# A DLRM tower on one core: every field of the first tile gathered, the last two tiles unpacked, each compare in four instructions

**Trace summary.** How to read it: one execution, slowest core, us unless ns; L and a number is a source line. 1 busy time by engine, 2 the same in 40 slices (tenths; PEclk the granted TensorE clock), 3 DMA queues, 4 the chain that set the end, 5 groups by cost and what they waited for, 6 DMA issues and landing times.

```text
span 643.0 us, 29009 instructions
## 1 busy us (share of the span) xinstructions
PE 544.4 (85%) x13088; PEld 495.6 (77%) x13088; DVE 290.5 (45%) x671; ACT 260.8 (41%) x749; POOL 447.4 (70%) x455
## 2 busy tenths in 40 slices
PE   2656799999999999989898889888998989893787
PEld 1655689898989888878887878787887888782787
DVE  3664265454545454543534453543534454422340
ACT  2443344444454544443434344442433544422441
POOL 6777587777777777777777777777777777775000
PEclk9888999999999999999999999998999999978795
DMA  6673234343434343434334343434334343553000
GB/s 179 214 260 100 78 97 114 110 113 110 120 110 113 108 115 104 120 100 122 104 111 113 101 118 102 112 103 114 107 105 116 107 116 103 157 193 96 2 3 1
DMA packets 31357, 71.89 MB, mean 112 GB/s; under 512 B 10873, under 2 KB 15618, under 8 KB 30978
## 3 DMA queue, kind: packets, MB, share of 16 engines
q0 software_dynamic: 21504, 58.75, 32.2%
q1 hardware_dynamic: 9586, 11.27, 5.8%
q10 hardware_dynamic: 144, 0.01, 0.0%
HBM read 69.06 MB, written 0.01 MB: 107 GB/s over the span
## 4 chain that ended last, share of the span: by engine, by line
PE 55%; POOL 18%; issue 11%; DMA 6%; DVE 5%; ACT 3%; SPq 2%; DVEq 0%; ACTq 0%
POOL emb L301 18%; PE pick_ps L353 17%; PE tr_ps L315 12%; PE gram_ps L336 12%; PE mlp_ps L368 7%; DMA emb<-tables,rows 5%; PE mlp_ps L384 3%; PE mlp_ps L376 3%; SPq L278 2%; DVE rest L466 1%; DVE hot L454 1%; DVE parts L468 1%; PE mlp_ps L391 1%; ACT dots L236 1%; DVE xt L221 1%
## 5 line engine op out<-in xcount | busy, mean ns | idle before, releaser
L301 POOL DMA_INDIRECT emb<-tables,rows x448 | 446.6, 997 | 143.0 <-issue 127.1
L221 DVE COPY xt<-tr_ps 128x256 f32<-128x256 f32 x224 | 84.6, 419 | 303.9 <-PE tr_ps L315 299.3
L353 PE MATMUL pick_ps<-hot,parts 128*128 128x128 bf16 x3072 | 191.9, 224 | 20.1 <-ACT xt L536 10.6
L353 PEld LDWEIGHTS pick_ps<-hot,parts 128*128 128x128 bf16 x3072 | 181.9, 100 | 25.0 <-issue 15.2
L315 PE MATMUL tr_ps<-ident,emb 128*128 128x128 f32 x896 | 138.5, 284 | 47.7 <-DMA emb<-tables,rows 23.7
L221 ACT COPY xt<-tr_ps 128x256 f32<-128x256 f32 x224 | 72.6, 378 | 188.5 <-PE tr_ps L315 188.0
L315 PEld LDWEIGHTS tr_ps<-ident,emb 128*128 128x128 f32 x896 | 100.7, 144 | 57.8 <-issue 42.9
L336 PE MATMUL gram_ps<-xt 128*32 128x32 f32 x8192 | 124.0, 202 | 12.0 <-issue 8.5
L336 PEld LDWEIGHTS gram_ps<-xt 128*32 128x32 f32 x8192 | 101.0, 112 | 42.3 <-issue 37.9
L536 ACT COPY xt<-pick_ps 128x256 f32<-128x256 f32 x64 | 39.4, 615 | 141.6 <-PE pick_ps L353 131.2
L236 DVE COPY dots<-gram_ps 32x64 f32<-32x64 f32 (+1 forms) x264 | 69.2, 262 | 18.8 <-PE gram_ps L336 15.3
(11 more groups left out here) (23 smaller groups left out, 114.0 us busy)
## 6 DMA issues: line engine op xcount, KB each, us to landing
emb<-tables,rows POOLq DMA_INDIRECT x448
stage<-picked SPq DMA_DIRECT2D x8, 512.0 KB, 4.2
want<-picked_ids SPq DMA_DIRECT2D x16, 128.0 KB
parts<-w_last SPq DMA_DIRECT2D x1, 2048.0 KB, 9.5
w_sb<-w SPq DMA_DIRECT2D x1, 1024.0 KB, 7.0
w_sb<-w SPq DMA_DIRECT2D x1, 512.0 KB, 7.7
out<-y SPq DMA_DIRECT2D x16, 0.5 KB
dots<-low SPq DMA_DIRECT2D x15, 7.5 KB
```

Source lines behind the costliest of these rows:

```text
L221: last = copy(xt[:, :, b0:b0 + ns, f0:f0 + nf], src)
L301: nc.gpsimd.indirect_dma_start(out=emb[:, g % RING, :], out_offset=None, in_=tables, in_offset=bass.IndirectOffsetOnAxis(ap=rows[:, g:g + ...
L353: last = nc.tensor.matmul(pick_ps[:, h, :], parts[:, i, f, v, h * P:(h + 1) * P], hot[:, n % 2, v, :], start=(v == 0 and i == 0), stop=(v ...
```

**Old kernel.**

- measured, median of 3: 648.61 us (645.28 to 649.73)
- the profiled execution: 644.83 us, span 643.0 us
- busy PE / DVE / ACT / POOL: 544.4 / 290.5 / 260.8 / 447.4 us
- granted clock, 222 to 342 us / 562 to 582 / 622 to 643: 1.00 / 0.75 / 0.61
- first gather starts: 3.37 us
- gathers issued after 559 us, mean: 945 ns

**Computes.**

```python
e = jnp.stack([tbl_f[ids[:, f]] for f in range(32)], axis=1)   # 2048 x 32 x 256
dots = jnp.einsum('bnd,bmd->bnm', e, e)
z = dots[:, iu, ju]                       # pairs i < j: 496 per sample
h = jnp.concatenate([z, dense_ctx], axis=1)                    # 2048 x 512
h = jnp.maximum(h @ W_top1 + b_top1, 0.0)                      # 512
h = jnp.maximum(h @ W_top2 + b_top2, 0.0)                      # 256
y = h @ W_top3                                                 # 2048 x 1
```

**Patch.** Tile 0 gathers all 32 fields (32 gathers, in eight spans of four fields for each 32 samples), so picks are made for tiles 1 to 15 alone, tile 1's in tile 0. Tiles 14 and 15 are not packed: each field's 32 products go to `wide`, eight blocks, with one weight tensor for both; layer 1 of tile 15 takes all its samples at once, and layers 1 and 2 of tile 14 move within tile 15. The compare of a pick becomes four instructions on a quarter each. Products of tile 15 lag by two pairs, both shares of a step together. The fields that are picked number four in both kernels.

```diff
 SPANS = TILE_WIDE + [(s0, f0, P // FG, FG) for s0 in range(0, P, P // FG) for f0 in range(G % FG, G, FG)]
+FIRST_SPANS = [(s0, f0, P // FG, FG) for s0 in range(0, P, P // FG) for f0 in range(0, NF, FG)]
...
+LAST_LAG = 2
 HOT_LEAD = 3
-FIRST_PICK_AT = [3, 6, 9, 11]
-SPLIT_AT = [0, 3, 6, 9]
+HOT_CUTS = 4
+SPLIT_AT = [0, 4, 8, 12]
+FIRST_PICK_AT = [4, 8, 12, 15]
 PICK_AT = [4, 6, 9, 11]
 LAYER1_AT = {0: [0], 1: [1], 2: [2, 3]}
 LAYER2_AT = 5
 LAYER3_AT = 7
-EARLY_LAYER1_AT = {9: [0], 10: [1], 11: [2, 3]}
+PLAIN_LAYER1_AT = [9, 10, 11, 12]
+PLAIN_LAYER2_AT = 13
 
...
-    NQ = NG // PAIR
+    NG = NGF + (NT - 1) * NGT
+    NQ = -(-NG // PAIR)
     LAST = NT - 1
     assert DH == 2 and DENSE == HALF and HALF == 16 and KH == 4 and NB2 == 2 and SS == P // FG
...
-        return [(t + 1, PICK_AT.index(i))] if t + 1 < NT and i in PICK_AT else []
+        at = PICK_AT if t else FIRST_PICK_AT
+        return [(t + 1, at.index(i))] if t + 1 < NT and i in at else []
 
     pick_order = [(first_pair(t) + i, u, f) for t in range(NT) for i in range(len(pairs_of(t))) for u, f in picks_due(t, i)]
     pick_number = {(t, f): n for n, (_, t, f) in enumerate(pick_order)}
...
+            if plain(t):
+                for jj in range(P // Q):
+                    lo = 1 if jj == 0 else 0
+                    last = copy(wide[Q * jj:Q * jj + Q, t % 2, lo:NJP, here], src[:, NJP * jj + lo:NJP * jj + NJP, :])
+                return last
             for jj in range(P // Q):
                 j0 = HALF + NJ * jj
-                last = copy(dots[Q * jj:Q * jj + Q, t % 2, :, here], src[:, j0:j0 + NJ, :])
-            if t < LAST:
-                own = Q * (t % 2)
-                return copy(low[own:own + HALF, :, here], src[0:HALF, 0:HALF, :])
-            for jj in range(P // Q):
-                last = copy(wide[Q * jj:Q * jj + HALF, :, here], src[0:HALF, NJ * jj:NJ * jj + NJ, :])
-            return last
+                copy(dots[Q * jj:Q * jj + Q, t % 2, :, here], src[:, j0:j0 + NJ, :])
+            own = Q * (t % 2)
+            return copy(low[own:own + HALF, :, here], src[0:HALF, 0:HALF, :])
...
+                         dense_t[:, (NT - 2) * P:B].rearrange("d (t s) -> d t s", s=P)).then_inc(last_loaded, 16)
+            for t in range(NT - 2):
...
-                if t == LAST - 1:
-                    sp.wait_ge(picked_out, len(pick_order))
-                    sp.dma_start(w1_last_sb, w1_last).then_inc(last_loaded, 16)
...
                     sp.dma_start(dots[Q * jj + HALF + c + 1:Q * jj + Q, t % 2, j, :],
                                  low[own + c + 1:own + HALF, c, :]).then_inc(packed[t % 2], 16)
                 sp.dma_start(dots[HALF:Q, t % 2, 0, :], dense_t[:, t * P:(t + 1) * P]).then_inc(packed[t % 2], 16)
-            for t in range(NT - 3, NT):
+            sp.wait_ge(picked_out, len(pick_order))
+            sp.dma_start(w1_last_sb, w1_last).then_inc(last_loaded, 16)
+            for t in range(NT - 4, NT):
                 sp.wait_ge(y_copied, t + 1)
                 sp.dma_start(out_row[:, t * P:(t + 1) * P], y[:, t % 2, :]).then_inc(out_stored[t % 2], 16)
...
                     pe.wait_ge(copied_even, (pairs + 1) // 2)
                     pe.wait_ge(copied_odd, pairs // 2)
-                    if s == 0:
+                    if s == 0 and t > 0:
                         pe.wait_ge(pick_copied, picks_until(t))
...
             def pick_rows(t, f):
                 n = pick_number[t, f]
-                if t == 0:
+                if t == 1:
...
-            def last_layer1(samples):
-                for b in range(KH):
-                    for j in range(2 * NJ):
-                        x = wide[:, j - NJ, samples] if j >= NJ else dots[:, LAST % 2, j, samples]
-                        last = nc.tensor.matmul(mlp_ps[:, b, samples], w1_last_sb[:, j, b * P:(b + 1) * P], x,
-                                                start=(j == 0), stop=(j == 2 * NJ - 1))
-                last.then_inc(layer1_done, KH)
+            def plain_layer1(t, b):
+                if b == 0:
+                    pe.wait_ge(dots_low, unit_number(t, len(units_of(t))))
+                    pe.wait_ge(dots_high, unit_number(t, len(units_of(t))))
+                    pe.wait_ge(last_loaded, 32)
+                    pe.wait_ge(y_copied, t)
+                for j in range(NJP):
+                    last = nc.tensor.matmul(mlp_ps[:, b, :], w1_last_sb[:, j, b * P:(b + 1) * P], wide[:, t % 2, j, :],
+                                            start=(j == 0), stop=(j == NJP - 1))
+                last.then_inc(layer1_done, 1)
...
-                    if t == LAST:
-                        for b in EARLY_LAYER1_AT.get(i, []):
-                            layer1(t - 1, b)
-            layer2(LAST - 1)
-            for t, s, groups in shares_due(NQ):
-                if s < STEPS - 1:
-                    multiply(t, s, groups)
+                    if t == LAST and i in PLAIN_LAYER1_AT:
+                        plain_layer1(t - 1, PLAIN_LAYER1_AT.index(i))
+                    if t == LAST and i == PLAIN_LAYER2_AT:
+                        layer2(t - 1)
             layer3(LAST - 1)
-            for t, s, groups in shares_due(NQ):
-                if s == STEPS - 1:
-                    multiply(t, s, groups)
-            pe.wait_ge(y_copied, LAST)
-            pe.wait_ge(last_loaded, 32)
-            pe.wait_ge(dots_low, unit_number(LAST, 2))
-            pe.wait_ge(dots_high, unit_number(LAST, 2))
-            last_layer1(slice(0, P - SS))
-            pe.wait_ge(dots_low, unit_number(LAST, 3))
-            pe.wait_ge(dots_high, unit_number(LAST, 3))
-            last_layer1(slice(P - SS, P))
+            for due in shares_due(NQ):
+                multiply(*due)
+            for b in range(KH):
+                plain_layer1(LAST, b)
             layer2(LAST)
             layer3(LAST)
...
                     dve.wait_ge(picked_out, n - 1)
-                nc.vector.tensor_tensor(
-                    hot[:, n % 2, :, :],
-                    want[:, t % 2, f, :].unsqueeze(1).to_broadcast([P, VT, P]),
-                    row_of[:, :].unsqueeze(2).to_broadcast([P, VT, P]),
-                    ALU.is_equal).then_inc(hot_made, 1)
+                for v in range(0, VT, VT // HOT_CUTS):
+                    last = nc.vector.tensor_tensor(
+                        hot[:, n % 2, v:v + VT // HOT_CUTS, :],
+                        want[:, t % 2, f, :].unsqueeze(1).to_broadcast([P, VT // HOT_CUTS, P]),
+                        row_of[:, v:v + VT // HOT_CUTS].unsqueeze(2).to_broadcast([P, VT // HOT_CUTS, P]),
+                        ALU.is_equal)
+                last.then_inc(hot_made, 1)
```

More of the change, by code:

```diff
@@ L17 @@
 NJ = HALF // 4
+NJP = NF // 4
 STEPS = 4
@@ L29 @@
 SPANS = TILE_WIDE + [(s0, f0, P // FG, FG) for s0 in range(0, P, P // FG) for f0 in range(G % FG, G, FG)]
+FIRST_SPANS = [(s0, f0, P // FG, FG) for s0 in range(0, P, P // FG) for f0 in range(0, NF, FG)]
+NGF = len(FIRST_SPANS)
 NGT = len(SPANS)
@@ L71, in dlrm_tower, with spans_of, first_gather, tile_of @@
     NT = B // P
-    NG = NT * NGT
-    NQ = NG // PAIR
+    NG = NGF + (NT - 1) * NGT
+    NQ = -(-NG // PAIR)
     LAST = NT - 1
     assert DH == 2 and DENSE == HALF and HALF == 16 and KH == 4 and NB2 == 2 and SS == P // FG
-    assert NG % PAIR == 0 and RING % PAIR == 0 and len(PICK_AT) == len(FIRST_PICK_AT) == len(SPLIT_AT) == K
+    assert RING % (2 * PAIR) == 0 and len(PICK_AT) == len(FIRST_PICK_AT) == len(SPLIT_AT) == K
+    def spans_of(t):
+        return SPANS if t else FIRST_SPANS
+    def first_gather(t):
+        return NGF + (t - 1) * NGT if t else 0
+    def tile_of(g):
+        return 1 + (g - NGF) // NGT if g >= NGF else 0
+    def gathers_of(q):
+        return range(PAIR * q, min(PAIR * q + PAIR, NG))
     def first_pair(t):
-        return t * NGT // PAIR
+        return first_gather(t) // PAIR if t < NT else NQ
     def pairs_of(t):
@@ L84, in last_pair, with plain @@
     def last_pair(t, s):
-        return max(t * NGT + n for n, (s0, _, ns, _) in enumerate(SPANS) if s0 < (s + 1) * SS and s0 + ns > s * SS) // PAIR
+        return max(first_gather(t) + n for n, (s0, _, ns, _) in enumerate(spans_of(t))
+                   if s0 < (s + 1) * SS and s0 + ns > s * SS) // PAIR
+    def plain(t):
+        return t >= NT - 2
     def units_of(t):
@@ L99, in shares_due @@
         due = []
-        for t in range(max(0, PAIR * q // NGT - 1), min(NT, PAIR * q // NGT + 1)):
+        for t in {tile_of(gathers_of(min(p, NQ - 1))[0]) for p in (q - LAG - 2, q) if p >= 0}:
             for s in range(STEPS):
-                at = last_pair(t, s) + LAG
-                if t == 0:
-                    at = max(at, FIRST_PICK_AT[-1] + 1 + s // 2)
+                at = last_pair(t, s) + (LAG if t < LAST else LAST_LAG)
                 for k, groups in enumerate(SHARES):
-                    if min(at + (0 if t == 0 else k), NQ) == q:
+                    if min(at + (k if t < LAST else 0), NQ) == q:
```

(117 more changed lines are left out.)

**After the run.** Run time went down by 5.8%.

The new kernel takes 611.35 us (median of 4 runs, 608.11 to 611.63) against 648.83 us (645.28 to 649.73): a ratio of 0.9416, 95% interval 0.938 to 0.9452. The profiled executions are 606.3 and 643.0 us long, so the traces share out 36.7 us. The profiled execution of the new kernel is the fastest of its runs (the others took 609.62 to 611.63 us), so a difference of 2 or 3 us between single traces is not finer than that.

The account below looks back on a forecast made before the run. GpSimd's gathers were taken to set the pace: ending near 580 us, plus a tail of 33, they give a span of 613 us, 30 less than before, or about 618 us measured (607 to 633).

Parts of the forecast that it names:

- four more gathers, +5 us: GpSimd's gathers in tile 0: four more at 1.25 us each add 5 us.
- in quarters a gather waits for one quarter only, -12: Gathers under VectorE's compares: of 17 us lost to compares, 5 us are left, so 12 us less.
- a lighter tile 0 removes most true waiting, -4: GpSimd's waits for transposes: four picks instead of eight in tile 0 remove most true waiting, about 4 us.
- the last layer 1: 8 us at full clock, 16 at half; I take 13: Tail, TensorE: 64 instructions of 128 columns take some 8 us, 16 at half clock; 13 us taken, against 18.0 before.
- plus 5 us because TensorE is still behind after the big weight load: Tail after the last gathers: TensorE still behind after the big weight load adds 5 us to the 33 us tail.
- 15 us for everything else in the tail: Tail: landing, last transposes, products, evictions, layers 2 and 3 and the output take 15 us.
- The way in which it might have ended slower: Back-to-back quarters hold gathers some 15 us more, TensorE falls behind in tile 15: about 655 us; slower by over 1%: 0.03.

**Why the prediction was right.**

The forecast was 618 us (607 to 633), from gathers that end near 580 us and a tail of 33. Measured were 611.35 us, 579.4 and 26.9. The direction and the gathers' sum held. In the tail one term, the last layer 1, was sized too large by 5.6 us, and two others were off in opposite ways and nearly cancelled, by luck.

By the traces the main cause is the tail behind the last gather, which fell from 51.8 to 26.9 us, 24.9 of the 36.7 us by which they differ. Two removed costs make most of it. First, TensorE no longer stands still for the packing copies of tile 14: with that packing put back alone, TensorE waited 9.0 us for the copies, its granted clock was 0.63 in the stretch behind, and the tail grew by 9.2 us. Second, layer 1 of the last tile is issued once over all samples instead of twice: with that put back alone, it took 16.0 us instead of 7.4 and the tail grew by 8.7 us. With both put back it was 46.2 us. What remains, 5.6 us, was not tried by itself. With tile 0's picks put back alone the tail grew by 5.4 us, so much of it may belong to that tile; the order and lag of the last products and the clock around them are the other candidates (before, layer 2 of tile 14 took 3.78 us, now 2.07).

The other 11.8 us are the earlier end of the gathers.

The measured times spread the gain more evenly. With one part at a time put back in the new kernel, whole compares cost some 13 us, tile 0's picks some 10, and both old parts of the tail together some 14, each to about 3 us. That is nearly the whole change of 38 us, and none of the three carries it alone.

- Step "four more gathers, +5 us": held, 452 gathers, still 0.945 us each when undisturbed and 0.30 us apart.
- Step "in quarters a gather waits for one quarter only, -12": held. Extra time beyond 945 ns a gather fell from 23.3 to 11.3 us; with the compares made whole again, and nothing else, the last gather ended 12.5 us later and the tail didn't change. The split behind it was a little off: gathers that overlap a compare hold about 22 us of extra before, where 17 were forecast, and about 8 now, where 5 were. The Trainium skill ("SBUF — State Buffer", section "Who interferes with whom") says that a VectorE instruction with two SBUF inputs contends with a GpSimd instruction that reads SBUF. The trace agrees: a gather that began at 312.99 under a compare that ended at 313.58 took 1.40 us instead of 0.95.
- Step "a lighter tile 0 removes most true waiting, -4": held as a sum (14.1 to 9.5 us; what is left is 31 times 0.3 us of issue). It is also what lets the quarters pay in full: in the kernel before, quarters alone shortened the gathers by 11.7 us, but 3.7 us of that went into longer waits for transposes (one of 9.6 us for the last transposes of tile 0), and the last gather ended only 7.1 us earlier. With tile 0's picks put back alone, the last gather ended 2.6 us later in spite of four gathers less.
- Step "the last layer 1: 8 us at full clock, 16 at half; I take 13": this is the term that was mis-sized. It took 7.4 us, at a granted clock of 1.00. The clock of 0.61 on which the step leaned is that of 622 to 643 us; over the old last layer itself (616.3 to 634.2 us) it was 0.79. In two parts at mostly full clock the same 128 instructions still took 16.0 us. What was saved is mainly half the instructions, each at some 112 ns whatever its columns. The Trainium skill ("TensorE: Matmul & The Clock Gate", section "LDWEIGHTS (loading the stationary operand)") has the time of a weight load go by its own columns; by its formula the estimate is 107 ns for 128. The trace agrees at full clock, where the instructions follow each other every 112 ns; at half clock they follow every 214 ns. The full 5.6 us hold some luck: four traces have 64 such instructions behind the same wait of 2.4 us, and the layer took 7.4 us in two of them, but 8.9 and 9.0 us in the others, some 3 us of each at half clock.
- Step "plus 5 us because TensorE is still behind after the big weight load": it failed in the larger part. TensorE stood still behind that load (552.1 to 556.7 us), and the next transposes began 7.4 to 8.9 us after their gathers. But from 570.6 us on it was 3.3 to 3.8 us, and 4.4 for the last ones (583.8 against 579.4). Elsewhere in this trace transposes begin as little as 1.8 us after their gather, so TensorE's own lag at the end is at most 2.6 us.
- Step "15 us for everything else in the tail": too small. All of the tail but the last layer 1 is 26.9 - 7.4 = 19.5 us, at least 16.9 of it without TensorE's lag. From the last transposes to the last layer 1 there are 8.5 us, as layers 2 and 3 of tile 14 stand between those transposes and the last products. With the 5 us of the step above, 20 us were forecast for these 19.5, so the last layer's 5.6 us are nearly all of the 6.1 by which the tail was off.

The way in which it might have ended slower, quarters that hold the gathers longer than a whole compare, didn't come about: the compares cost VectorE more (85.6 us against 72.9 when whole), the gathers less.

**What to carry to other kernels.**

Where GpSimd issues gathers back to back and VectorE's compares hold them up, as here, cut those into short instructions, even if VectorE gets busier; then see that no other engine fills the freed time with a wait. At the end of a kernel, count weight loads, not columns (here up to 128), and leave out a layout step (here the packing) whose wait has no other work to hide behind. Splitting the last layer over samples to start it earlier costs a second pass of weight loads: here the layer took 8.6 us more, 1.7 of them at the lower clock, for a start 2.2 us earlier.

**What the runs showed that I had not expected.**

- The clock fell on a busy engine. TensorE was busy all the time with 32-column matmuls when its granted clock went from 1.00 (620 to 625 us before) to 0.80 (625 to 628) and 0.50 (628 to 634), and the layers behind paid: 3.80 us for layer 2 instead of 2.06. The same came with the split alone (3.79 us).
- The stall for the packing cost the tail hardly more than its 9.0 us, with 32 instructions saved in tile 14's layer 1: TensorE was at 0.63 from 581 to 587 us, busy for 5.64 us of the 6, and at 1.00 from 587 to 598 us. In the last layer 1, behind another wait of 2.4 us, it was lower once more (0.76 from 598 to 605 us), though TensorE was busy for 6.80 us of those 7.
- A layer 1 instruction of 32 columns cost as much as one of 96 or 128: 112 to 116 ns.
